# Order of the dense layers behind the last tile of a recommendation kernel: second layer of tile 14 in two blocks after the folded sums of tile 15, one weighted sum and one store for the last two tiles

## The diff under test

In the last tile, octet 3 now follows octet 2 directly; chunks 2 and 3 of the first dense layer of tile 14 and the weighted sum of the block before (`top3`) stand behind octet 3. The second dense layer of tile 14 moves behind `z_sums`: its block 0 ahead of the first layer of tile 15, its block 1 behind that layer; both write to the PSUM banks of `rows0_sums`. The weighted sums of tiles 14 and 15 fill the two halves of one bank, with one wait on `y`, one copy and one store of 256 numbers in place of two of 128. ScalarE's copies follow the same order.

```diff
--- before.py
+++ after.py
@@ -368,7 +368,7 @@
         V_ACT = [i for i in range(QUADS) if i not in V_DVE]
         COLS = (slice(0, P), slice(P, BLK))
         BOTH = slice(0, BLK)
-        EVALS = BLOCKS - 1 + 2
+        EVALS = BLOCKS
 
         def strided(view, at, dims):
 
@@ -482,7 +482,6 @@
                                          dense_part[k][:, cols]
                                          ).then_inc(s_parts, 16)
 
-            y_tiles = out.rearrange("(t b) o -> t o b", b=P)
             y_pairs = out.rearrange("(g b) o -> g o b", b=BLK)
 
             def spread_gram(t, u):
@@ -522,8 +521,7 @@
             tile(BLOCKS - 2, 0)
             for t in range(TILES - 3, TILES):
                 tile(t // 2, t % 2, ids=False)
-            for u in range(2):
-                store(BLOCKS - 1 + u, y_tiles[TILES - 2 + u], COLS[u])
+            store(BLOCKS - 1, y_pairs[BLOCKS - 1], BOTH)
             sp.wait_ge(s_out, 16 * (EVALS + FREE))
 
         @block.gpsimd
@@ -675,11 +673,13 @@
                                    stop=n in (Z2_SLABS - 1, NS - 1))
                 mm.then_inc(s_z, 1)
 
-            def top1(e, done, cols, dense, chunks, single=False):
+            def top1(e, done, cols, dense, chunks, single=False, last=False):
 
                 width = cols.stop - cols.start
                 if chunks[0] == 0:
-                    if single:
+                    if last:
+                        pe.wait_ge(s_h1c, M1 * e)
+                    elif single:
                         pe.wait_ge(s_h2c, M2 * e)
                     else:
                         pe.wait_ge(s_yc, e + FREE)
@@ -693,13 +693,13 @@
                     pe.matmul(h, wt1_sb[:, 1, n], z_sb[:, 1, cols], start=False, stop=False)
                     pe.matmul(h, wt1d_parts[:, n], dense_parts[:, dense], start=False, stop=True).then_inc(s_h1, 1)
 
-            def top2(e, cols, chunks):
+            def top2(e, cols, chunks, banks=TOP_BANK):
 
                 if chunks[0] == 0:
                     pe.wait_ge(s_h1c, M1 * (e + 1))
                 for c in chunks:
                     for k in range(M1):
-                        mm = pe.matmul(bank[:, TOP_BANK[c], 0:cols.stop - cols.start],
+                        mm = pe.matmul(bank[:, banks[c], 0:cols.stop - cols.start],
                                        wt2_sb[:, k, c * P:(c + 1) * P], h1_sb[:, k, cols],
                                        start=(k == 0), stop=(k == M1 - 1))
                     mm.then_inc(s_h2, 1)
@@ -710,13 +710,14 @@
                 pe.matmul(to[:, 0:cols.stop - cols.start], ones_sb[:], h2_sb[:, 0, cols],
                           start=True, stop=True).then_inc(s_y, 1)
 
-            def top3_direct(e, cols):
-
-                pe.wait_ge(s_h2c, M2 * (e + 1))
+            def top3_direct(e):
+
                 pe.wait_ge(s_yc, e + FREE)
-                for k in range(M2):
-                    mm = pe.matmul(y_bank[:, 0:cols.stop - cols.start], wt3_sb[:, k:k + 1], h2_sb[:, k, cols],
-                                   start=(k == 0), stop=(k == M2 - 1))
+                for u in range(2):
+                    pe.wait_ge(s_h2c, M2 * (e + u + 1))
+                    for k in range(M2):
+                        mm = pe.matmul(y_bank[:, COLS[u]], wt3_sb[:, k:k + 1], h2_sb[:, k, COLS[u]],
+                                       start=(k == 0), stop=(k == M2 - 1))
                 mm.then_inc(s_y, 1)
 
             def octet(g, u, t, o):
@@ -757,15 +758,15 @@
                 octet(g, 1, t, 1)
                 top1(*earlier, (0, 1), single=True)
                 octet(g, 1, t, 2)
+                octet(g, 1, t, 3)
                 top1(*earlier, (2, 3), single=True)
                 top3(g - 1, BOTH, y_bank)
-                octet(g, 1, t, 3)
-                top2(e, COLS[0], range(M2))
                 z_sums(t, 1)
-                top3_direct(e, COLS[0])
-                top1(e + 1, TILES, COLS[1], slice(P * t, P * TILES), range(M1), single=True)
+                top2(e, COLS[0], (0,), T_BANK)
+                top1(e + 1, TILES, COLS[1], slice(P * t, P * TILES), range(M1), last=True)
+                top2(e, COLS[0], (1,), T_BANK)
                 top2(e + 1, COLS[1], range(M2))
-                top3_direct(e + 1, COLS[1])
+                top3_direct(e)
 
             pe.wait_ge(s_packed, 2)
             for i in V_AHEAD:
@@ -904,10 +905,10 @@
                     act.activation(h1_sb[:, c, cols], bank[:, TOP_BANK[c % 2], 0:cols.stop - cols.start], ACT.Relu,
                                    bias=bt1_sb[:, c:c + 1]).then_inc(s_h1c, 1)
 
-            def copy_h2(e, cols, chunks):
+            def copy_h2(e, cols, chunks, banks=TOP_BANK):
                 for c in chunks:
                     act.wait_ge(s_h2, M2 * e + c + 1)
-                    act.activation(h2_sb[:, c, cols], bank[:, TOP_BANK[c], 0:cols.stop - cols.start], ACT.Relu,
+                    act.activation(h2_sb[:, c, cols], bank[:, banks[c], 0:cols.stop - cols.start], ACT.Relu,
                                    bias=bt2_sb[:, c:c + 1]).then_inc(s_h2c, 1)
 
             def copy_y(e, cols, frm=bank[0:1, TOP_BANK[0]]):
@@ -954,16 +955,15 @@
                 octet(g, 1, t, 1)
                 copy_h1(e, COLS[0], (0, 1))
                 octet(g, 1, t, 2)
+                octet(g, 1, t, 3)
                 copy_h1(e, COLS[0], (2, 3))
-                octet(g, 1, t, 3)
                 copy_y(g - 1, BOTH, y_bank)
-                copy_h2(e, COLS[0], range(M2))
                 copy_z(t, 1)
-                copy_h1(e + 1, COLS[1], (0,))
-                copy_y(e, COLS[0], y_bank)
-                copy_h1(e + 1, COLS[1], range(1, M1))
+                copy_h2(e, COLS[0], (0,), T_BANK)
+                copy_h1(e + 1, COLS[1], range(M1))
+                copy_h2(e, COLS[0], (1,), T_BANK)
                 copy_h2(e + 1, COLS[1], range(M2))
-                copy_y(e + 1, COLS[1], y_bank)
+                copy_y(e, BOTH, y_bank)
 
             round_parts(0)
             round_parts(1)
```

## What the kernel has to compute

```python
def _cin_layer(x_prev, x0, W, b):
    return jnp.einsum('bik,bjk,hij->bhk', x_prev, x0, W) + b[None, :, None]
x1 = _cin_layer(e, e, W1, b1)            # e: 2048 x 26 x 32, W1: 128 x 26 x 26
x2 = _cin_layer(x1, e, W2, b2)           # W2: 128 x 128 x 26
z = jnp.sum(jnp.concatenate([x1, x2], axis=1), axis=-1)   # 2048 x 256
h = jnp.concatenate([z, dense_ctx], axis=1)               # 2048 x 272
h = jnp.maximum(h @ W_top1 + b_top1, 0.0)                 # 272 -> 512
h = jnp.maximum(h @ W_top2 + b_top2, 0.0)                 # 512 -> 256
y = h @ W_top3                                            # 256 -> 1
```

## Where the time went without the edit

| what | us |
|---|---|
| median of 3 runs | 463.9 (463.83 to 467.54) |
| the profiled execution | 461.97 |
| its span in the profile | 460.1 |
| TensorE matmuls busy | 445.2 (97%) |
| TensorE weight loads busy | 426.7 (93%) |
| ScalarE busy | 330.2 (72%) |
| VectorE busy | 329.8 (72%) |

### One profiled run, no edit

One profiled execution on the slowest core, in us unless ns is written; L12 is line 12 of the kernel. 1 busy time (PEld: TensorE's weight loads), 2 busy tenths in 40 slices (PEclk: granted clock), 3 DMA queues, 4 the chain that ended last, 5 costly groups with the idle time before them and its releaser, 6 DMA issues.

```text
span 460.1 us, 11693 instructions
## 1 busy us (share of the span) xinstructions
PE 445.2 (97%) x4494; PEld 426.7 (93%) x4494; DVE 329.8 (72%) x512; ACT 330.2 (72%) x922; POOL 315.4 (69%) x328
## 2 busy tenths in 40 slices
PE   4999987999999999999999999999999999999997
PEld 4879987999999999999999999999999999999996
DVE  6569999694959497785959495967869495948000
ACT  4679755968776776778686777778676867677652
POOL 5787777777777777777777777777777777772000
PEclk9999997999999999999999999999999999999999
DMA  9552020111202020201111020202020110100000
GB/s 209 148 160 39 15 56 13 34 38 23 49 17 55 13 54 13 54 13 45 23 21 47 15 53 13 54 13 55 13 54 13 20 48 16 17 14 14 1 9 0
DMA packets 27305, 17.96 MB, mean 39 GB/s; under 512 B 11482, under 2 KB 24977, under 8 KB 27281
## 3 DMA queue, kind: packets, MB, share of 16 engines
q1 hardware_dynamic: 14688, 12.10, 9.2%
q0 software_dynamic: 10368, 5.33, 7.5%
q10 hardware_dynamic: 2224, 0.21, 0.4%
HBM read 15.81 MB, written 0.01 MB: 34 GB/s over the span
## 4 chain that ended last, share of the span: by engine, by line
PE 87%; DVE 8%; ACT 3%; issue 1%; DMA 1%; DVEq 0%; ACTq 0%
PE bank L632 24%; PE bank L674 23%; PE bank L618 15%; PE bank L646 7%; PE bank L702 6%; PE bank L692 3%; PE bank L693 3%; PE bank L566 2%; DVE one_hot_sb L1013 2%; ACT sums_sb L827 1%; DVE products_sb L1070 1%; PE bank L563 1%; DVE blockdiag_sb L1007 1%; PE bank L710 1%; PE bank L694 1%
## 5 line engine op out<-in xcount | busy, mean ns | idle before, releaser
L538 POOL DMA_INDIRECT embedding_sb<-tbl,idx_all_sb x324 | 315.2, 973 | 102.0 <-issue 98.4
L1013 DVE TENSOR_TENSOR one_hot_sb<-lookup_ids_sb,bank 125x2048 bf16<-125x2048 int32 (+1 forms) x30 | 115.2, 3881 | 0.0
L674 PE MATMUL bank<-sums_sb,shared_sb 128*128 128x128 f32 x992 | 114.6, 276 | 0.0
L674 PEld LDWEIGHTS bank<-sums_sb,shared_sb 128*128 128x128 f32 x992 | 112.0, 192 | 2.6 <-issue 2.6
L877 ACT ACTIVATE sums_sb<-bank 128x432 f32<-128x432 f32 x128 | 68.0, 531 | 41.4 <-PE bank L632 40.3
L869 ACT ACTIVATE sums_sb<-bank 32x96 f32<-32x96 f32 (+1 forms) x256 | 64.8, 253 | 3.0
L632 PE MATMUL bank<-blockdiag_sb,shared_sb 128*128 128x108 f32 x512 | 65.8, 283 | 0.0
L632 PE MATMUL bank<-blockdiag_sb,products_sb 128*128 128x108 f32 x512 | 64.5, 279 | 0.0
L632 PEld LDWEIGHTS bank<-blockdiag_sb,shared_sb 128*128 128x128 f32 x512 | 61.2, 196 | 0.0
L632 PEld LDWEIGHTS bank<-blockdiag_sb,products_sb 128*128 128x128 f32 x512 | 59.7, 192 | 0.0
L891 ACT ACTIVATE blockdiag_sb<-shared_sb 32x256 f32<-32x256 f32 (+1 forms) x96 | 43.6, 454 | 18.1 <-DVE shared_sb L1053 17.0
(11 more groups left out here) (111 smaller groups left out, 487.9 us busy)
## 6 DMA issues: line engine op xcount, KB each, us to landing
lookup_ids_sb<-ids_lookup SPq DMA_DIRECT2D x15, 384.0 KB, 3.5
embedding_sb<-tbl,idx_all_sb POOLq DMA_INDIRECT x324, 2.3
w_top_sb<-w_top_in SPq DMA_DIRECT2D x2, 512.0 KB
sums_sb<-gram_sb SPq DMA_DIRECT2D x64, 16.0 KB
sums_sb<-w2t SPq DMA_DIRECT2D x1, 640.0 KB, 9.8
blockdiag_sb<-tbl SPq DMA_DIRECT2D x4, 156.2 KB
sums_sb<-w2t SPq DMA_DIRECT2D x1, 512.0 KB, 8.4
sums_sb<-gram_sb SPq DMA_DIRECT2D x32, 8.0 KB
```

Of the source, the lines that this page charges most:

```text
L538: pool.indirect_dma_start(out=E[u][:, f * K:(f + 1) * K], out_offset=None, in_=tables[f], in_offset=bass.IndirectOffsetOnAxis(ap=idx_all[: ...
L674: mm = pe.matmul(z, V[rows, s, :], T[rows, s, COLS[u]], start=n in (0, Z2_SLABS), stop=n in (Z2_SLABS - 1, NS - 1))
L1013: dve.tensor_tensor(one_hot[:, c:c + m * n, :].rearrange("p (f c) b -> p f c b", f=m), ids_sb[u][0:LR, i:i + m, :].unsqueeze(2).broadcast_ ...
```

## Forecast, written ahead of the run

TensorE was taken to bound the kernel, busy 97% of the span. Terms -1.80 + 0.12 + 0.40 + 0.10 = -1.2 us from 463.9 us gave 462.7 us, range 461.5 to 464.1 us.

## Timing with the edit

About level: a run takes 0.35% less time than it did.

| | before | after |
|---|---|---|
| median of 22 runs each, us | 463.83 | 462.24 |
| ratio, 95% interval | | 0.9965 (0.9951 to 0.9979) |
| span of the profiled execution, us | 460.1 | 460.3 |
| tail in that execution, us | 26.76 | 25.33 |

What follows compares the result with a forecast made beforehand.

Steps and rivals of the forecast that it cites:

- within 1% as forecast: Whole kernel: time within 1% of the kernel before, chance 0.97; faster by over 1% 0.01, slower by over 1% 0.02.
- The layer leaves its old place: Ahead of the folded sums: tile 14's second layer goes, its full 1.80 us gained, ScalarE's octet 3 copies staying covered.
- the strongest way to a slower time: Octets 2 and 3 back to back: reordered copies could delay the folded sums by, say, 2 us, giving 464.7 us.
- Block 0 in the gap of z: Behind the folded sums: 0.90 us of matmuls overfill ScalarE's z copy, 0.64 us plus 0.14 us issue, by 0.12 us.
- Block 1 in the gap behind the first layer: At the 0.5 us wait for the last first-layer copy: 0.90 us of matmuls overfill it by 0.40 us.
- no more exposed than before: Behind the last second layer: tile 14's weighted sums run inside the 0.5 us wait, only the other half's 0.60 us follows.
- copy of y +0.1 us: At the kernel's end: the copy, now 256 wide, takes 0.37 us against 0.27 us, 0.1 us more.
- The ceiling of the prediction: Gain bounded by fillable gaps, some 1.3 us, plus the half weighted sum; over 1% (4.6 us) out of reach.

## Looking back

### Why the prediction was right, and where its terms were off

**The main cause.** The second dense layer of tile 14, 1.80 us of matmuls, left the busy part of TensorE ahead of the folded sums and went into two gaps behind them in which TensorE had waited for ScalarE (0.8 us for the copies of z, in which only the first weighted sum had run, and about 0.5 us for the last copy of the first layer). In its new place it costs almost nothing: with those 16 matmuls left out, the tail of the kernel (from octet 1 of the last tile to the end of the last copy of y) took 25.11 us against 25.33 us with them. The tail was 26.76 us before; the 1.43 us that it lost are 0.31% of the time, and the kernel measured 0.35% faster (ratio 0.9965, interval 0.9951 to 0.9979). The other two parts of the change were needed or cost a little: without octet 3 moved forward 0.90 of the 1.43 us are lost, and the merging alone made the tail 0.11 us longer. The predicted 462.7 us (-1.2 us) stands against 462.24 us (-1.6 us, interval 1.0 to 2.3), within the range given and within 1% as forecast.

**The layer leaves its old place: full 1.80 us.** Right, 1.77 us by the trace. The prediction counted it whole, since the first-layer chunks and the weighted sum now behind octet 3 would cover ScalarE's copies of that octet. They do: the folded sums start only when ScalarE has made both copies of the octet's second products (the later of its two groups of matmuls), which is so at 441.91 + 1.09 = 443.00 us, and their first matmul starts at 443.97 us.

```profile
441.91 1.09 ACT L878 ACTIVATE sums_sb<-bank 128x432 f32<-128x432 f32 x2
```

The stretch ahead of the folded sums shrank by 1.96 us, the folded sums grew from 6.93 to 7.12 us, together -1.77 us. The extra 0.16 and 0.19 us belong together: the group that follows the one-column weighted sum pays to get started, and that was octet 3 before (1.27 us for its first products) and is the folded sums now (octet 3 takes 1.11 us). The cover itself was tested: with octet 3 put back directly ahead of the folded sums TensorE stood for 0.70 us at a copy and the tail was 26.23 us. This was also the strongest way to a slower time that the prediction named, the two octets back to back; after the change no wait of TensorE shows there.

**Block 0 in the gap of z: predicted +0.12 us.** Mis-sized: it is -0.01 us, nothing. Block 0 is the first half of the moved layer, 8 matmuls; the 0.12 us were its 0.90 us less 0.78 us of copy and issue. The timeline shows that the room was larger. The kernel before, the kernel after, and the kernel with both blocks in this gap:

```profile
451.42 0.63 ACT L898 ACTIVATE top_activations_sb<-bank,cin_bias_k_sb 128x128 f32<-128x128 f32 x2 [5.91 <-PE bank L674]
...
452.19 0.46 PE L692 MATMUL bank<-top_activations_sb,w_top_sb 128*128 128x128 f32 x2 [0.28 <-ACT top_activations_sb L898]
```

```profile
451.00 1.06 PE L702 MATMUL bank<-top_activations_sb,w_top_sb 128*128 128x128 f32 x8
451.20 0.62 ACT L899 ACTIVATE top_activations_sb<-bank,cin_bias_k_sb 128x128 f32<-128x128 f32 x2 [5.91 <-PE bank L672]
451.97 0.46 PE L692 MATMUL bank<-top_activations_sb,w_top_sb 128*128 128x128 f32 x2
```

```profile
451.00 1.95 PE L702 MATMUL bank<-top_activations_sb,w_top_sb 128*128 128x128 f32 x16
...
452.78 0.39 PE L692 MATMUL bank<-top_activations_sb,w_top_sb 128*128 128x128 f32 x2
```

Block 0 starts at 451.00 us, 0.16 us before the end that the profile gives the folded sums (451.16 us). The first layer behind it starts 0.15 us after the copies of z end (451.82 us), as it did before (0.14 us after 452.05 us): it still starts by z and not by the end of block 0. So the room is 0.97 us and not 0.78. With both blocks in the gap the starts of the two groups lie 1.78 us apart, so 8 matmuls would need about 0.89 us (an estimate, half of it), and TensorE still waits some 0.08 us for z.

**Block 1 in the gap behind the first layer: predicted +0.40 us.** Mis-sized too: +0.24 us. The prediction took block 1's 0.90 us less a wait of 0.5 us (0.44 us in the chain). But the second layer of tile 15 took 2.06 us when it started behind the wait, where 16 such matmuls in a stream took 1.80 us. Filling the gap saved the wait and this 0.26 us, together 0.70 us by the chain; block 1's cost of 0.24 us says 0.66 us. With both blocks in the first gap, and the second bare again, that layer took 2.05 us again and the tail 25.84 us.

The timeline divides the 0.26 us. The second layer of tile 14 before, in a stream; the second layer of tile 15 before, behind the wait; block 1 with that layer after:

```profile
442.40 1.87 PEld L702 LDWEIGHTS bank<-top_activations_sb,w_top_sb 128*128 128x128 f32 x16
442.49 1.97 PE L702 MATMUL bank<-top_activations_sb,w_top_sb 128*128 128x128 f32 x16
```

```profile
455.17 1.86 PEld L702 LDWEIGHTS bank<-top_activations_sb,w_top_sb 128*128 128x128 f32 x16 [0.69 <-ACT top_activations_sb L904]
455.17 2.05 PE L702 MATMUL bank<-top_activations_sb,w_top_sb 128*128 128x128 f32 x16 [0.46 <-ACT top_activations_sb L904]
```

```profile
454.27 2.76 PEld L702 LDWEIGHTS bank<-top_activations_sb,w_top_sb 128*128 128x128 f32 x24
454.33 2.89 PE L702 MATMUL bank<-top_activations_sb,w_top_sb 128*128 128x128 f32 x24
```

In the stream the group starts 0.16 us before the group ahead of it ends (442.49 against 442.65 us) and takes 1.97 us from its own start; behind the wait nothing overlaps and it takes 2.05 us. So about 0.17 us is the overlap that a wait destroys, and 0.08 us a slower group. The weight loads go with it: behind a wait they had stood idle for 0.69 us and the first starts at the same time as its matmul; in a stream the first load starts 0.06 to 0.09 us ahead of its matmul, under the last matmuls of the group before. The Trainium skill, page "TensorE: Matmul & The Clock Gate", section "Step-by-step: what each phase is for", says that TensorE pulls weight loads ahead of running matmuls and that the emptying of the array after one matmul overlaps the filling by the next. The trace agrees with the first by the load's start. The ends of matmuls are modelled in the profile, so no run here shows the second, and that the late weight load causes the 0.08 us was not tested.

**The weighted sums: predicted no more exposed than before, copy of y +0.1 us.** Right. From the end of the second layers to the start of the copy it is 1.14 us before and 1.15 us after, although 8 matmuls stand there in place of 4; the first four run while ScalarE makes the last copy. The copy of 256 numbers took 0.37 us, that of 128 took 0.27 us. With only this merging applied to the kernel before, the tail was 26.87 us and the time did not move (ratio 1.0006, 0.9997 to 1.0015). By itself it costs 0.1 us and brings none. It also took the first weighted sum out of the gap that block 0 now fills; the moved layer with sums, copies and stores still separate was not run, so what the merging is worth beside the move stays open.

**The sum.** Predicted -1.80 + 0.12 + 0.40 + 0.10 = -1.2 us (-1.18); in the trace -1.77 - 0.01 + 0.24 + 0.01 + 0.10 = -1.43 us. The difference of 0.25 us is nearly all in the two gaps (0.13 and 0.16 us), each of which holds more matmul work than the wait that the prediction read. It is smaller than the uncertainty of the measured time, so it is shown by the trace and not by the times. The ceiling of the prediction (gaps of 1.3 us and half a weighted sum) was not reached; its 1.3 us are too low for the same reason, 0.97 + 0.66 = 1.6 us by the readings above.

### What to carry to other kernels

Where an in-order engine alternates with another one at the end of a kernel, look for independent work that stands ahead of that alternation and put it into its waits, one piece to each; here 1.80 us of matmuls became 0.22 us. Count more room than the wait that is listed: here 0.90 us of matmuls fitted into a stretch read as 0.78 us, and 0.66 of 0.90 us into one read as 0.5 us. Check what the moved work had been covering: without the second move, octet 3 ahead of other work, 0.90 of the 1.43 us would have been lost. Below half a per cent, compare one stretch that both traces have in the same form: the spans of single executions said 460.1 before and 460.3 us after, the reverse of the medians, and the execution profiled before was shorter than all 22 runs.

### What the runs showed of the hardware that was not expected

TensorE pays for starting behind a wait beyond the wait itself. For 16 matmuls of 128x128 it took 2.05 or 2.06 us behind the wait (the traces before, with the merging alone, with both blocks in the first gap, and without the layer) in place of 1.79 or 1.80 us in a stream (before and with both blocks in the first gap). Before the change 0.17 us of it is that a group in a stream starts before the group ahead of it ends, and 0.08 us that the group itself is slower (2.05 against 1.97 us). Starts alone show the second part too: behind a wait the second chunk of the first layer (a quarter of it, five matmuls) starts 0.58 us after the first (452.19 and 452.77 us before), in a stream 0.51 us (452.78 and 453.29 us with both blocks in the first gap). Another slow start needs no long wait: a group behind the one-column weighted sum loses 0.16 us, octet 3's first products taking 1.27 us there and 1.11 us behind octet 2. The weight loads stand idle ahead of such a group, with no engine named that they wait for; the folded sums after the change, in the timeline:

```profile
443.97 7.00 PEld L672 LDWEIGHTS bank<-sums_sb,shared_sb 128*128 128x128 f32 x62 [0.44 <-issue]
```

What holds them there was not tested.
